# New tables for the order, the banks, the evicting engines, the zero matmuls and the table loads of a four-layer transformer kernel

## The diff under test

All tables of letters and digits are replaced. The set of pieces stays the same, but: 36 instead of 32 `ex` items are emptied by VectorE (bits of `EX_ON_V`; by stage 9, 9, 1, 9, 3, 1 become 12, 8, 0, 11, 2, 3); five instead of two `q`/`k` pieces of the window stage are emptied by VectorE; the digits of `FILL_DIGITS` sum to 484 instead of 286 (units of 128 columns); `LOAD_LATER` has 12 entries instead of 10, one for each load of a table behind the first, and they are 0 to 4 instead of 0 to 144.

```diff
-EX_ON_V = [[0, 0, 0, 0], [2, 11, 10, 14], [10, 14, 10, 10], [0, 8, 0, 0], [7100], [7], [1]]
-WINDOW_ON_V = {'q': [0, 0, 0, 0], 'k': [1, 0, 0, 1]}
+EX_ON_V = [[0, 0, 0, 0], [15, 5, 15, 9], [15, 4, 13, 0], [0, 0, 0, 0], [32109], [3], [7]]
+WINDOW_ON_V = {'q': [1, 1, 1, 0], 'k': [1, 0, 1, 0]}
...
 TAKEN = [
-    ("qeerrrggggrqggeerrreeggqeerrqrrgeggrrrqmmeeeqeeeqoofqmmeemmmqooeoggmmmggfmmmmfmmggmmmfmmmhhmfgmo"
+    ("qqqqggerrrreeeeerrrgeerqrrrgggggeererqreegmmmemeeeqooofmoqqemmggmmmgggmmgmmmgmgmmfmfmmfmfmhogfom"
...
 BANK_DIGITS = [
-    "012345012345123045124305140253142051240315203542103524103521035413054120345120345210342510342510",
+    "012345012345012301243501204132543125403132534051342103541230542530412350142305124035124035210425",
...
 FILL_DIGITS = [
-    "000000000000000000000000000000000000000100000000000000000000000000000000000000000000000000000000",
-    "000000000000010001000000001000000000000000000001000000000000000000000000000000000000000000000000",
-    "00010130004060000000000000000000000000000000000000000000000000000000000010006040000a000100200000",
-    "00000000100030000010000010000000100570000i600000000000000000000012000000201000040000000020100070",
-    "0100000a0000000000000000000000000000000086l65000f020086l60000m66000f020085",
+    "000000000000000000003000000000000000010200000003030020000000000000000000000000000000000000000000",
+    "000000002000000020014003000100001013020000000000200000000200010200000000000000010000000000000000",
+    "008000000002920030000010400000000000000000020000000000000000000022200400a000002020b0010030a00002",
+    "03080040300000400140020730290000030006900057a06500608g040b00l00000400021000000000000000604000300",
+    "000006000000090000000000000000000000000000000074k54000f040175k50000k55000f040174",
 ]
-LOAD_LATER = [0, 7, 123, 32, 32, 95, 140, 114, 144, 29]
+LOAD_LATER = [0, 1, 0, 0, 0, 0, 1, 1, 3, 0, 4, 0]
```

More of the change, by code:

```diff
@@ L394 @@
 TAKEN = [
-    ("qeerrrggggrqggeerrreeggqeerrqrrgeggrrrqmmeeeqeeeqoofqmmeemmmqooeoggmmmggfmmmmfmmggmmmfmmmhhmfgmo"
[L396 to L399, removed]
-     "mmmaaaaaiiiimmmmmmmmaaaaaaaaaaaiiiimmmmmmmmaaa"),
@@ L401 @@
[L401 to L408, removed]
@@ L409 @@
-    ("qqqqqqaaccabaacqcbdaadccbdabddicdbaiccbiikdkkbdkabalcldjlbjljjcacdbdbdbaaaaa"),
+    ("qqqqggerrrreeeeerrrgeerqrrrgggggeererqreegmmmemeeeqooofmoqqemmggmmmgggmmgmmmgmgmmfmfmmfmfmhogfom"
+     "ofoofoahhoaooaooohoohhohhofaaooiiiihofoffmcfnncmmnncmpppmpffnfnfncmnnncfhkhhannnhhnhnnknnnkpahhn"
+     "nnookannppphooppboopppapppcbbcppppcppappbccabdcdjjjjadaanandncdniiiiccmllmnmmncllmmbpappabpappbk"
+     "kkdkadadooibdioooiidbodccbdmcdddcmllcllpkbkpppbbkkpmpmmdjjoodmnndbjjadanndalllnnlbooobobcccbbjja"
+     "appajpcncjapcppnndcdnnndcbacccbaabdaaaddbbbdabadadddccbbbbddabbiiiiimimmimiimimmmmiiiimmimmmmimm"
+     "mmmaaaaaiiiimmmmmmmmaaaaaaaaaaaiiiimmmmmmmmaaa"),
@@ new lines @@
+    ("qqqqeqggqeeeeeeeqeggggggegeeeeeeefeqqqggggggggfgffhffffahfahahhhhhhiiiffifcfmmmccmfffffhhkahhhhk"
+     "khhhkaaoooobcbbccaadccjdjdjjaananiiiicmllmmmcllbacppaakkbdbkkddoiooiddcicbcilldbllikkbkjjdkddjja"
+     "bknaalblbbclccljjljajjcadaccacddbcccabbaaaaadbddcdbabdddbdcbbbbdabiiiimimimiiiimmiiimiimmimmmaaa"
+     "aaaiiiimmaaaaaaaaaaiiiimmmaa"),
+    ("rrrrrrrrrrrerrqrgmmmmooooemmmmmmmmmmmmgmooooaooooooafaoohioiiincnnnppppncmcfnnnknnnnnnaknnkknhpp"
+     "ppopppbpacppppcapbcbdajjjjdndcniiiillnmllappbpkadkakkobdidobicdidmdcmcllllibpkpppkbpmmkjjdmnnkjj"
+     "dadnonlooobolcbbaalljppjccnjppjpnnndncabddbbdcbaabdiiiimiimiiimiiiimiimimmaiiiimmmmaaaaaiiiimmma"),
@@ L410 @@
+    ("qqqqqqqcaadaccbabccbaacdaaadbddicdbidcbiikkkbdkdacalbblccljljjjacddbbdbaaaaa"),
 ]
 BANK_DIGITS = [
-    "012345012345123045124305140253142051240315203542103524103521035413054120345120345210342510342510",
-    "432514023541025341025413205414312410254032154301254310253014230514251340254120514204521043520145",
-    "230145230142531024510234541501425032512453104235105402140312054320134201530531450341521541254021",
-    "302154153414530152013205401340213024135025025042014230310154215134250134205134210415234534015342",
@@ L416 @@
-    "54125421541203542103542054123054130245132013240513240513240513240513240513240513",
+    "012345012345012301243501204132543125403132534051342103541230542530412350142305124035124035210425",
+    "310243501235104235102403152404304135412034152043512305412352305431502413520435041350523421035420",
+    "135213054210354021534021215324104532410530243140321520543512305415215132054120431413451413245124",
+    "235142013520154315243143140013401301453523523052053531425305031423541203514205314025143025134025",
@@ L417 @@
+    "34053403154032504132503450142135023145012403152403152403152403152403152403152403",
 ]
 FILL_DIGITS = [
-    "000000000000000000000000000000000000000100000000000000000000000000000000000000000000000000000000",
-    "000000000000010001000000001000000000000000000001000000000000000000000000000000000000000000000000",
-    "00010130004060000000000000000000000000000000000000000000000000000000000010006040000a000100200000",
-    "00000000100030000010000010000000100570000i600000000000000000000012000000201000040000000020100070",
```

## The program it belongs to

```python
x = L0(x)   # adaLN, full self-attention, + gate; cross-attention to 77 tokens; adaLN, gelu MLP, + gate
x = L1(x)   # adaLN, self-attention in shifted windows of 64; cross-attention over the top 16 of 77; swiglu MLP
x = L2(x)   # adaLN, rotary self-attention under a given mask; masked cross-attention; gelu MLP
x = L3(x)   # adaLN of both sides, cross-attention to 77 tokens, + x

# the step of layer 1 that VectorE carries
scores = jnp.einsum('bqhd,bkhd->bhqk', q, k) / jnp.sqrt(jnp.float32(D))
top_s, top_i = jax.lax.top_k(scores, TOPK)          # TOPK = 16
attn = jax.nn.softmax(top_s, axis=-1)
```

## Where the time went without the edit

| what | value |
|---|---|
| three runs | 278.63, 279.82, 282.22 us (median 279.82) |
| span of the profiled execution, slowest core (core 4) | 281.6 us |
| spans of the eight cores | 276.0 to 281.6 us, granted TensorE clock 0.956 to 0.980 |
| TensorE matmul busy | 253.3 us (90%) |
| VectorE busy | 215.2 us (76%) |
| ScalarE busy | 190.4 us (68%) |
| GpSimd busy | 90.3 us (32%) |
| chain that ended last | PE 55%, DVE 25%, ACT 9%, issue 5%, DMA 3%, POOL 2% |

### Profiler output for the unedited kernel

One profiled execution on the slowest core, in us unless ns is written; L12 is line 12 of the kernel. 1 busy time (PEld: TensorE's weight loads), 2 busy tenths in 40 slices (PEclk: granted clock), 3 DMA queues, 4 the chain that ended last, 5 costly groups with the idle time before them and its releaser, 6 DMA issues.

```text
span 281.6 us, 8366 instructions; the slowest of 8 cores (276.0 to 281.6 us)
## 1 busy us (share of the span) xinstructions
PE 253.3 (90%) x3036; PEld 176.8 (63%) x3049; DVE 215.2 (76%) x871; ACT 190.4 (68%) x533; POOL 90.3 (32%) x144
## 2 busy tenths in 40 slices
PE   5969999999989999999989999677999999878875
PEld 2535666556657778877767786356789757634532
DVE  5379999999863457589999968999999999345361
ACT  4525477789999979889699745568562587505542
POOL 4300046120308472033883516837651000000110
PEclk9779999999999999999999759968999999999999
DMA  6889500000000000000000000000000000000000
GB/s 141 244 260 335 218 2 4 3 2 4 2 3 9 0 2 2 3 2 3 0 0 5 5 0 3 0 2 2 0 3 0 2 0 2 3 0 3 1 0 12
DMA packets 3073, 9.07 MB, mean 32 GB/s; under 512 B 779, under 2 KB 2008, under 8 KB 2648
## 3 DMA queue, kind: packets, MB, share of 16 engines
q1 hardware_dynamic: 2528, 8.34, 9.8%
q10 hardware_dynamic: 504, 0.18, 0.2%
HBM read 8.41 MB, written 0.07 MB: 30 GB/s over the span
## 4 chain that ended last, share of the span: by engine, by line
PE 55%; DVE 25%; ACT 9%; issue 5%; DMA 3%; POOL 2%; SPq 0%; DVEq 0%; ACTq 0%; POOLq 0%
PE bank L1405 15%; PE outputs L1717 6%; PE bank L1458 4%; DVE left L1345 4%; PE bank L1527 3%; PE bank L1658 3%; DVE top L1339 2%; DVE left L1132 2%; DVE top L1351 2%; ACT PQ L1048 2%; PE outputs L1733 2%; DMA ada_then_heads<-in_ada 2%; PE bank L1601 2%; PE bank L1621 2%; PE bank L1568 2%
## 5 line engine op out<-in xcount | busy, mean ns | idle before, releaser
L842 POOL TENSOR_TENSOR rstd<-veps,half_neg 128x1 f32<-128x1 f32 x27 | 15.2, 561 | 117.4 <-DVE veps L1118 117.4
L1315 DVE TENSOR_REDUCE mmax<-bank 128x1 f32<-128x512 f32 x64 | 40.4, 683 | 4.2 <-PE bank L1527 3.9
L943 ACT ACTIVATE PT<-bank 128x512 f32<-128x512 f32 x64 | 35.0, 602 | 5.0 <-PE bank L1658 4.3
L1048 ACT ACTIVATE PQ_others<-bank,shift 128x77 f32<-128x77 f32 (+1 forms) x144 | 33.2, 344 | 7.4 <-DVE shift L1348 5.8
L1048 ACT ACTIVATE PQ<-bank,shift 128x77 f32<-128x77 f32 (+2 forms) x80 | 25.5, 437 | 13.3 <-DVE shift L1324 11.0
L1324 DVE TENSOR_REDUCE shift<-bank 128x4 f32<-128x308 f32 (+2 forms) x56 | 26.7, 516 | 7.3 <-PE bank L1568 4.0
L945 ACT ACTIVATE PT<-bank 77x512 f32<-77x512 f32 (+2 forms) x40 | 22.5, 603 | 4.7 <-PE bank L1405 3.9
L1206 DVE COPY PT<-bank 77x512 f32<-77x512 f32 (+2 forms) x32 | 21.2, 681 | 5.3 <-PE bank L1405 5.3
L1405 PE MATMUL bank<-ident,PQ_others 128*77 128x128 f32 (+1 forms) x144 | 22.8, 297 | 1.6 <-ACT PQ_others L1048 1.4
L1421 PE MATMUL bank<-spread_out 128*128 128x512 bf16 (+3 forms) x89 | 22.1, 319 | 0.8 <-issue 0.3
L858 POOL TENSOR_SCALAR left<-left 128x308 f32<-128x308 f32 x16 | 15.7, 982 | 19.7 <-DVE left L1132 18.7
(11 more groups left out here) (169 smaller groups left out, 581.0 us busy)
## 6 DMA issues: line engine op xcount, KB each, us to landing
W<-in_w SPq DMA_DIRECT2D x1, 1920.0 KB, 25.9
ada_then_heads<-in_ada SPq DMA_DIRECT2D x1, 1664.0 KB, 10.4
Wg<-in_raw SPq DMA_DIRECT2D x1, 1088.0 KB, 20.1
rows<-in_row SPq DMA_DIRECT2D x1, 896.0 KB, 17.2
context_then_hidden<-in_wc SPq DMA_DIRECT2D x1, 512.0 KB, 14.2
rope<-in_rope SPq DMA_DIRECT2D x1, 512.0 KB, 20.3
vrows<-in_vrow SPq DMA_DIRECT2D x1, 448.0 KB, 12.9
W<-in_w SPq DMA_DIRECT2D x1, 384.0 KB, 20.4
```

The lines of the kernel that those rows point to most:

```text
L943: act.activation(to, frm, ACT.Exp, scale=SCALE).then_inc(ready_by_scalar.sem, 1)
L1048: ins = act.activation(unturned(b, n)[:, k], src[:, k], ACT.Exp, bias=shift[:, b, n % slots, i:i + 1], scale=1.0 if s == TOPK16 else -1.0)
L1315: dve.tensor_reduce(mmax[:, b, t, h:h + 1], src[:, :], AX, ALU.max).then_inc(empty, 1)
```

## Measured

The edit cost 8.2% of the run time.

The changed kernel takes 304.11 us (303.26 to 307.98, 4 runs) against 279.34 us of the kernel before: 1.0824 times as long, 95% interval 1.0722 to 1.0926. The ratios compare only runs in which neither die was held back by a lower clock (here without the run of 307.98 us), and since only the lowest of the four runs with the old head and the new rest, further down, was such a run, it is given beside their median.

The account below looks back on a forecast made before the run. Bound by TensorE to 160 and from 200 to 240 us, VectorE at 170 to 200, a chain of waits behind 240. Gains 4.0 + 2.6 + 1.0 less 3.1 and 0.7 make 3.8 us: 276.0 us, range 269 to 283.

Parts of the forecast that it names:

- a better interleaving of the four streams: Whole schedule of the four streams: the new order interleaves them better, taken as 1 us gained, priced by no row.
- a full clock at 160 to 170 us: At 160 to 170 us, TensorE busy at granted clock 0.60: full clock would give back at most 4.0 us.
- a fifth of their 15.3 us on the path: 198 added zero matmul units cost 15.3 us on TensorE; most fit idle time, 3.1 us lost on the path.
- The rival of the forecast: Zero matmuls fall where TensorE is full, all 15.3 us on the path: 288.5 us; slower by over 2% given 0.13.
- Four more copies on VectorE: Four more evictions by VectorE cost 2.7 us, in stages with room except layer 2; 0.7 us counted as lost.
- Loads placed right behind the last user: Chain of waits: two table loads of 1.28 us each would leave it, giving back 2.6 us.
- The tail: Behind 240 us, one stream, a chain of waits: left nearly as it was, fills as large, order fixed by dependence.

Follow-up runs that it names:

- the old head and the new rest: Old order, banks and evicting engines for TensorE's first 304 of 534 pieces, new ones behind, old zero-matmul numbers, table loads re-placed; 294.1 us median, 287.97 lowest.

## Review

### Why the prediction was wrong

The forecast was 276.0 us, in a range of 269 to 283 us; the kernel took 304.11 us, 1.0824 times the kernel before (1.0722 to 1.0926). The sign was wrong and the range was too narrow.

**The main cause** is the new schedule of the pieces itself, with its banks, evicting engines and table loads, and not the zero matmuls. With the new schedule and the old numbers of zero matmuls the kernel took 300.16 us, 1.0707 times the kernel before (1.0626 to 1.0788); with the old schedule and the new numbers it took 290.74 us, 1.0366. The forecast had put the schedule in as a gain of 1 us for a better interleaving of the four streams, "which no row prices". That is the step that failed: it measured a loss of 19.6 us (300.16 - 280.54). A term without a row deserved a wide range on both sides, not a small gain.

Where that loss lies: with the new tables only for TensorE's first 306 of 534 pieces the kernel took 296.77 us (1.0554), with the new tables only behind the first 304 it took 294.1 us at the median and 287.97 in its lowest run. So both parts lose, the first more. On cores of equal clock (0.980 and 0.982) the changed kernel begins the first top-16 block at 137.7 us instead of 126.0. From there to the last block it takes 67.3 us instead of 64.8; the late start is never made up. In the first 120 us, with nearly all zero matmuls removed from both, the old order did 1564 matmuls and the new one 1386, at the same busy time of TensorE (113.20 and 112.01 us). Two groups that both had done in full, 320 matmuls in all, covered 27.6 us in the old order and 32.8 in the new one, with the mean time of one nearly unchanged: they overlap less. So a full TensorE in the profile doesn't show how much it gets done. In this kernel a piece that stands on top of its engine's list and isn't ready also holds back all behind it; how much of the loss that is was not measured. Part of the late start can be seen, 36 conditioning matmuls of 4.17 us ahead of the first row maximum; with them moved later, and nothing else fitted to that, the kernel took 306.88 us, so their share is argued and not shown. Nor do the runs part the order of the pieces from their banks.

**The clock.** The forecast had 4.0 us back from a full clock at 160 to 170 us. It had called that the most there is, and then put all of it in; and the stretch was peculiar to the slowest core and one other: in the kernel before only two of eight cores were below full clock there (0.81 and 0.60), while all eight were at 180 to 190 us (0.55 to 0.75). In the changed kernel all eight are at full clock at 180 to 190 us, and all eight fall at 130 to 140 us (0.52 to 0.83). The fall moved, and on the slowest core, where it lasts to 150 us, it grew: that core's mean clock went from 0.956 to 0.943, and the slowest core lies 12.4 us behind the fastest instead of 5.6. This is 6.8 us of the 19.9 between the two profiled spans. It is tied to the schedule: without the zero matmuls between the start and the last 34 bank pieces the new order ran at clocks of 0.899 to 0.914 (all cores of the profiled execution) and took 304.75 us, the old one at 0.928 to 0.967 and took 282.47 us. With the 286 units of the kernel before the new order ran at 0.920 to 0.953, with its own 484 at 0.943 to 0.982. So the added zero matmuls hold up a clock that the new schedule would else lose.

**The zero matmuls.** The forecast counted a fifth of their 15.3 us on the path, 3.1 us. On the new order 1.0824 against 1.0707 is 1.1%, 3.1 us; but the intervals (1.0722 to 1.0926, 1.0626 to 1.0788) overlap, so the runs don't confirm the figure, and it would be luck, since 15.3 us was itself too low. It was priced from 22.1 us for 286 units of 128 columns, while that row holds 246 of them; on a core that has all records they went from 24.2 to 42.8 us, 18.6 us more. On the old order, for which they had not been placed, they cost 10.2 us. The rival of the forecast, all of them on the path and 288.5 us, had the right sign and the wrong cause.

**The evictions.** Four more copies on VectorE were counted at 0.7 us. It is seven more, with three `q` and `k` pieces, and the sum hides 37 that changed engine: 22 to VectorE and 15 to ScalarE. With all 37 put into the old order the kernel took 291.22 us (1.0373, 1.0298 to 1.0449), 11.0 us more, of which a part can be due to their places, which were not searched. Its fastest core, at a clock of 0.982, ended 4.6 us later than that of the kernel before. That each eviction moves when a bank comes free is a reading, not a measurement.

**The table loads.** Loads placed right behind the last user were to leave the chain of waits and give back 2.6 us. In the changed kernel four loads of 1.28 us stand in it instead of two, so 2.6 us more where 2.6 us less were counted. ScalarE does its list in order, so a load ahead of a piece that is due can delay it; that this is what happened is argued. No run changed the loads alone, and the 19.6 us of the schedule hold what they cost. The Trainium skill, "ScalarE: Activation LUTs", section "What ACT_TABLE_LOAD costs", gives about 1283 ns for the load; the trace agrees, with a mean of 1283 ns over 13 loads. The same section of the Trainium skill adds some 1380 ns of drain for a switch, which no row here shows apart.

**The tail.** It was said to stay nearly as it was. On the two cores of equal clock it became 3.0 us shorter, from 44.2 to 41.2 us behind the start of the last masked scores: the one part in which the new tables win.

### What to carry to other kernels

A new static schedule has to be timed on the chip before anything is concluded from it, and a term for it that no row prices needs a wide range on both sides: busy times taken under one order carry neither the overlap of the matmuls nor the clock of another. Before a row's time is divided by a count from the program, count its records: the one used here lacked ten. Compare two orders by the start times of a few marks that both must pass (first and last row maximum, first and last top-16 block), on cores of equal clock; busy shares don't rank them, as a fuller TensorE (92% against 90%) went with a slower kernel here. Where the slowest of eight cores is the metric, look at the spread of the cores as well as at the fastest one, since they can be lost apart.

### What was not expected of the hardware

The granted clock fell while TensorE was recorded as full. The two windows ahead of the fall, core 1 of the changed kernel:

```profile
110.00:120.00 10.00, 9.67 (x132) 8.15 (x131) 8.19 (x24) 8.39 (x30) 4.49 (x7) 1.00 0.01 3
120.00:130.00 10.00, 10.00 (x158) 7.63 (x158) 7.00 (x16) 7.21 (x30) 0.00 (x0) 1.00 0.01 2
```

It is busy 9.67 and 10.00 us of 10, and then the clock is at 0.73 and 0.50 (130 to 140 and 140 to 150 us), with 9.89 and 10.00 us busy. In steps of 2 us the clock is 1.00 up to 134 us, then 0.64, then 0.50, and TensorE is recorded as busy 2.00 us in every step from 120 to 150 us but one, 1.89 us at 130 to 132. The two levels can be read from equal work of the kernel before, first its core 4 at a granted clock of 0.50 (158 to 168 us), then its core 0 at 1.00 (150 to 168 us):

```profile
159.87 2.11 PE L1553 MATMUL bank<-ada_then_heads 8*64 8x64 f32 x48
...
166.44 1.06 PE L1405 MATMUL bank<-ident,PQ_others 128*64 128x128 f32 x4
```

```profile
156.55 1.27 PE L1553 MATMUL bank<-ada_then_heads 8*64 8x64 f32 x48
...
161.37 0.60 PE L1405 MATMUL bank<-ident,PQ_others 128*64 128x128 f32 x4
```

Four transposes take 1.06 us on the first and 0.60 on the second, 48 window products 2.11 and 1.27 us. This agrees with the two levels of 1.2 and 2.4 GHz in the Trainium skill, "TensorE: Matmul & The Clock Gate", section "What's actually happening", which lets recent busyness set the clock. Where that is read as "a TensorE that the profile shows busy keeps its clock", the measurement decides against it, with the 2 us steps above. Recorded busy time is no measure of work done here either: the same 320 matmuls covered 27.6 us in one order and 32.8 us in the other. The pieces of these stretches include products of 8 rows by 64 columns and many small transposes; that these are the reason wasn't tried. The same program lost its clock on some cores and kept it on others: at 130 to 140 us all eight were below full clock, at 140 to 150 us only two (0.50 and 0.63). So the time lost varies by core and run, and the metric takes the core that lost most.
